# Sparse attention over four chosen heads: where the softmax denominators and head gates are applied, and which engine copies the transposed exponentials

## The chip, the cores and the metric

The kernel runs on one core of a Trainium2 chip. The metric is the device time of one execution in microseconds (us), lower is better. Engines run in order, each on its own list of instructions, and meet only at semaphores: PE (TensorE, matrix multiply), DVE (VectorE), ACT (ScalarE), POOL (GpSimd) and SP (SyncE, here only a DMA queue).

## The reference, cut to what matters

Two blocks run over x of shape (2, 1024, 256): cross attention, a mixture of experts, cross attention again, and at the end a self attention in which only 4 of 16 heads are computed for each batch element. The change touches that last stage alone.

```python
def _L1_ffn_ref(x, Wq, bq, Wk, bk, Wv, bv, Wr, br, Wo, bo):
    ...
    dist = softmax(mean(x @ Wr + br, axis=1))
    top_vals, top_idx = top_k(dist, 4)
    sparse = zeros_like(dist).at[..., top_idx].set(top_vals)
    g = take_along_axis(softmax(sparse, axis=1), top_idx)   # one gate per batch element and head
    ...
    Qk, Kk, Vk = Q[idx] * g, K[idx] * g, V[idx] * g
    scores = einsum('bksd,bktd->bkst', Qk, Kk) / sqrt(64)
    attn = softmax(scores, axis=-1)
    out = einsum('bkst,bktd->bksd', attn, Vk)
    return out @ Wo + bo
```

The gates of Q and K go into the scale of the scores. The gate of V and the softmax denominator are one factor for each row (token) and head, and they may be multiplied in anywhere behind the exponential.

## The kernel before, in words

Everything is float32. A tile t is 128 of the 2048 tokens, so there are 16 tiles (NT), 8 for each batch element; a tile has 4 heads k, and a head's scores are a 128 x 1024 matrix against all keys of the batch element. Every engine's list is written out by hand as a function body(t) called for each tile: tiles 0, 1, 6, 7, 8, 14 and 15 are unrolled, and the others run in loops of two tiles (steps, L53, with UNIT_TILES). The engines meet at semaphores whose names begin with e_.

For one head, before the change:

- PE makes the scores, s_make (L1457): four matmuls of 512 columns, two for each half n of the keys (high and low part of the keys), into psS[k % 2].
- DVE takes the row maximum, maxima (L1155 and the small L1157 that scales and negates it).
- ACT computes the exponential with the row sum as a by-product, exp (L737), from psS into probs_e[k % 2], which the profile calls b_all.
- DVE inverts the sum and multiplies the whole 128 x 1024 matrix by inverse and gate, scale (L1138 and L1140). That sets e_pn.
- PE waits for e_pn and transposes eight 128 x 128 blocks into psP (L1185). There is one psP, so the copies of the head before must be through (e_pT).
- ACT copies psP in two halves to probsT_e, pT_copy (L743, the profile says kblk).
- For heads 1 and 3, PE multiplies the values by the transposed probabilities of the pair, 32 matmuls that use 64 columns of the array each (L1501), into psB.

For each tile once: ACT copies psB to oT_e (L748), PE multiplies by the output weights (out_y, L1472), DVE adds the bias and then x (y_add, L1163, L1165), and SP writes the tile out (L403). For tile t + 2 PE makes the queries (q_make, L1417), ACT and DVE split them into high and low part (q_copy L711, q_low L1109), and POOL sends them across partitions by DMA (q_across, L572, L446, L567). On ACT q_copy stands between the transposed copies of heads 2 and 3; on DVE q_low stands last in the tile. On PE the order for each head is: first half of the scores of the head two further on, wait for e_pn, transposes, second half of those scores.

## Time and profile before

| what | value |
| --- | --- |
| median of 3 runs | 884.69 us (882.73 to 887.59) |
| the profiled execution | 882.75 us, its span 881.0 us |
| busy share of the span | PE 86%, DVE 60%, ACT 47%, POOL 38% |
| last stage, from the first transposes of tile 0 to the end of the span | 642.6 us to 881.0 us |
| granted TensorE clock, mean of the span | 0.949 |

All numbers below come from the profiled execution, which is at the low end of the three runs. A row of a grouped view names the line of the kernel, the engine, the operation, output and inputs with their shapes, and the count; behind the bar stand busy time and mean duration, and behind the second bar the idle time in front of them with what ended it. The matmul ends are modelled, so a busy PE isn't a PE at its peak: the chain of waits, which counts each instruction only until the next one starts, gives the pace. The program's names stand for buffers that several stages share: b_all is probs_e, kblk is probsT_e or values, experts is any small buffer in the arena.

### The profile page before, as it was taken

The numbers are of one execution on the slowest core, as the hardware profiler recorded it, in microseconds if no ns is written. First come the engines' busy times: TensorE is split into PE (matmuls) and PEld (weight loads), VectorE is DVE, ScalarE is ACT, GpSimd is POOL, SyncE is SP. The second block draws the span as 40 slices with busy tenths as digits, with TensorE's granted clock in tenths as the row PEclk, the third lists the DMA queues.
The fourth block names the chain that finished last, engine by engine and source line by source line (L and its number), as shares of the span: only waits on it lengthen the run. The fifth ranks groups of instructions, "written<-read, shape, count | busy, mean of one in ns | idle before, by whom it ended". The sixth has DMA issues, their size and how long they took to land.

```text
span 881.0 us, 17846 instructions
## 1 busy us (share of the span) xinstructions
PE 760.1 (86%) x5803; PEld 623.8 (71%) x5804; DVE 524.3 (60%) x1228; ACT 409.8 (47%) x850; POOL 333.5 (38%) x373
## 2 busy tenths in 40 slices
PE   5899973599999999999966888738889999999997
PEld 4577642499999999999954666525567777777775
DVE  3788855333333333333324999865477878787874
ACT  1465631133333333333312556543367777777774
POOL 2353421535555555555423988624200101010100
PEclk9999977699999999999985999968999999999999
DMA  7980046012222222222227377204400000000000
GB/s 212 379 297 1 1 144 244 25 25 36 36 36 37 37 38 37 36 36 38 33 38 173 80 183 168 44 0 103 101 4 22 16 21 16 22 16 21 14 22 13
DMA packets 78650, 61.83 MB, mean 70 GB/s; under 512 B 46432, under 2 KB 72624, under 8 KB 78480
## 3 DMA queue, kind: packets, MB, share of 16 engines
q1 hardware_dynamic: 65936, 44.69, 17.2%
q0 software_dynamic: 12576, 16.55, 10.7%
q8 instruction: 25, 0.41, 0.2%
q14 instruction: 17, 0.14, 0.1%
q10 hardware_dynamic: 96, 0.04, 0.0%
HBM read 43.40 MB, written 11.57 MB: 62 GB/s over the span
## 4 chain that ended last, share of the span: by engine, by line
PE 56%; DVE 15%; issue 11%; ACT 8%; POOL 4%; DMA 3%; DVEq 1%; ACTq 0%; SPq 0%; POOLq 0%
PE psS L1372 15%; PE psB L1388 14%; PE psP L1185 5%; PE psB L1501 3%; PE psS L1457 3%; DVE q_lo_r L1109 2%; ACT b_all L737 2%; ACT q_r L711 2%; ACT kblk L743 2%; PE psA L1226 2%; PE psS L1244 2%; DVE b_all L1140 2%; PE psA L1185 2%; DVE experts L884 2%; PE psP L1442 2%
## 5 line engine op out<-in xcount | busy, mean ns | idle before, releaser
L1372 PE MATMUL psS<-hT,kblk 128*128 128x128 f32 x1248 | 148.2, 278 | 1.3 <-issue 0.9
L1372 PEld LDWEIGHTS psS<-hT,kblk 128*128 128x128 f32 x1248 | 144.7, 194 | 2.0 <-issue 1.1
L1388 PE MATMUL psB<-experts,hid 128*128 x624 | 141.2, 380 | 0.8 <-DVE y_sb L1037 0.8
L1388 PEld LDWEIGHTS psB<-experts,hid 128*128 128x128 f32 x624 | 115.7, 190 | 15.2 <-issue 1.2
L532 POOL DMA_INDIRECT d_x<-y_sb,carry x39 | 63.1, 1619 | 119.5 <-DVE y_sb L1041 119.5
L308 ACT COPY kblk<-experts 128x1024 f32 x39 | 40.8, 1046 | 125.9 <-PE psS L1372 121.1
L743 ACT COPY kblk<-psP 128x512 f32<-128x512 f32 x128 | 68.7, 589 | 57.5 <-PE psP L1185 57.2
L1155 DVE TENSOR_REDUCE experts<-psS 128x1 f32<-128x1024 f32 x64 | 78.3, 1224 | 26.9 <-PE psS L1457 25.1
L308 DVE COPY kblk<-experts 128x1024 f32 x39 | 27.1, 696 | 112.1 <-PE psS L1372 111.2
L1457 PE MATMUL psS<-keys_r,q_r 128*128 128x512 f32 x256 | 86.5, 431 | 2.5 <-ACT b_all L737 2.0
L737 ACT ACTIVATE b_all<-psS,experts 128x1024 f32<-128x1024 f32 x64 | 76.8, 1209 | 12.9 <-DVE experts L1157 12.4
L1185 PEld LDWEIGHTS psP<-ident,b_all 128*128 128x128 f32 x512 | 56.9, 140 | 31.0 <-DVE b_all L1140 9.6
L1185 PE MATMUL psP<-ident,b_all 128*128 128x128 f32 x512 | 68.1, 276 | 12.2 <-DVE b_all L1140 9.8
L572 POOL TENSOR_TENSOR pool_scratch<-minus_half 128x1 f32<-128x1 f32 x16 | 3.1, 194 | 191.7 <-DVE q_lo_r L1109 191.7
L518 POOL DMA_INDIRECT hn<-d_h,row_i x39 | 48.7, 1248 | 18.0 <-issue 11.3
L1185 PE MATMUL psA<-ident,hn 128*128 128x128 f32 x142 | 29.3, 289 | 28.2 <-DVE hn L811 12.8
L1140 DVE TENSOR_SCALAR b_all<-b_all,experts 128x1024 f32<-128x1024 f32 x64 | 52.0, 813 | 2.3
L1037 DVE TENSOR_TENSOR y_sb<-psB,b_all 128x256 f32<-128x256 f32 x39 | 16.5, 424 | 61.1 <-PE psB L1388 57.4
L461 POOL TENSOR_TENSOR experts<-experts 128x512 f32<-128x512 f32 x32 | 40.8, 1274 | 31.5 <-ACT experts L607 31.5
L1052 DVE TENSOR_SCALAR hid<-psS,b1T 128x128 f32<-128x128 f32 x156 | 44.0, 344 | 10.9 <-issue 7.7
L1185 PEld LDWEIGHTS psA<-ident,hn 128*128 128x128 f32 x142 | 17.3, 143 | 44.7 <-issue 37.1
L1457 PEld LDWEIGHTS psS<-keys_r,q_r 128*128 128x128 f32 x256 | 40.0, 190 | 10.2 <-ACT b_all L737 4.8
(223 smaller groups left out, 1376.2 us busy)
## 6 DMA issues: line engine op xcount, KB each, us to landing
experts<-L_ffn_w SPq DMA_DIRECT2D x16, 1024.0 KB, 12.8
experts<-fside_Bx16xSxS SPq DMA_DIRECT2D x16, 512.0 KB, 4.4
keys_r<-keys_r POOLq DMA_DIRECT2D x16, 256.0 KB, 4.2
d_h<-hid SPq DMA_DIRECT2D x8, 256.0 KB, 3.3
d_x<-X SPq DMA_DIRECT2D x8, 256.0 KB, 3.5
q_r<-q_lo_r POOLq DMA_DIRECT2D x32, 64.0 KB, 2.3
out<-X SPq DMA_DIRECT2D x16, 128.0 KB, 1.7
X<-x SPq DMA_DIRECT2D x1, 1536.0 KB, 10.1
```

The lines of the kernel that those rows point to most:

```text
L308: copy(w1_now[:, c, :], experts[:, bass.ds(e, 1), c * F:(c + 1) * F].rearrange("p o n -> p (o n)")).then_inc(done, 1)
L518: pool.indirect_dma_start(out=hn[:, j % 2, :], out_offset=None, in_=d_h, in_offset=bass.IndirectOffsetOnAxis(ap=row_i[:, j:j + 1], axis=0))\
L532: pool.indirect_dma_start(out=d_x, out_offset=bass.IndirectOffsetOnAxis(ap=add_to_i[:, j:j + 1], axis=0), in_=y_sb[:, j % 2, :], in_offset ...
L737: act.activation(probs_e[:, k % 2, :], psS[:, k % 2, :], ACT.Exp, bias=mx_e[:, k % 2, 1:2], scale=score_scale[:, r // TB, 0, k:k + 1], acc ...
L743: act.copy(probsT_e[:, k % 2, half * TB // 2:(half + 1) * TB // 2, :], psP[:, half * 512:(half + 1) * 512].rearrange("p (c n) -> p c n", c ...
L1052: last = dve.tensor_scalar(hid_T[:, r % 2, f, :], psS[:, r % 2, f * P:(f + 1) * P], b1T[:, bass.ds(e * FC + f, 1)], 0.0, ALU.add, ALU.max)
L1140: dve.tensor_scalar(probs_e[:, k % 2, :], probs_e[:, k % 2, :], sum_e[:, k % 2, 1:2], chosen[:, r // TB, k:k + 1], ALU.mult, ALU.mult).the ...
L1155: dve.tensor_reduce(mx_e[:, k % 2, 0:1], psS[:, k % 2, :], AX, ALU.max).then_inc(G["e_mx"], 1)
L1185: return pe.transpose(dst, src, ident[0:n, 0:n])
L1372: last = pe.matmul(psS[:, r % 2, f * P:(f + 1) * P], w1_now[:, c, f * P:(f + 1) * P], hT[:, r % 2, c, :], start=c == 0, stop=c == KC - 1)
L1388: last = pe.matmul(psB[:, 0:D], hid_T[:, r % 2, f, :], experts[:, bass.ds(e, 1), o:o + D].rearrange("p o n -> p (o n)"), start=f == 0, sto ...
L1457: ins = pe.matmul(psS[:, k % 2, n * 512:(n + 1) * 512], q_e[:, r % 2, k % 2, k // 2, :], keys[r // TB][k][:, n * 512:(n + 1) * 512], start ...
```

## The change

It has four parts, all in the last stage.

1. The exponentials are transposed as they come from ACT. scale is gone. PE's transposes wait for e_p, the exponential's own semaphore.
2. Denominators and gates are applied behind the value matmuls. DVE inverts the four sums of a tile in one instruction (sums_inverse). POOL spreads them times the gates to a 128 x 256 tile (row_scales). PE transposes that tile into the second half of psB (row_scaleT, two transposes behind the value matmuls of heads 2 and 3). ACT copies it to SBUF (row_scaleT_copy), and DVE multiplies psB by it while it writes oT_e (oT_scaled), in place of ACT's oT_copy.
3. Each transposed head is copied by ACT (blocks 0 to 3) and DVE (blocks 4 to 7), each half 128 x 512. PE waits for e_pT_act and e_pT_dve.
4. The order is written by pairs of heads. PE: transposes of head 2j, all the scores of the next two heads, transposes of head 2j + 1, query or output matmuls, value matmuls of the pair. ACT's q_copy stands between the exponentials of heads 2 and 3, and DVE's q_low stands ahead of the copy of head 2. The output bias is added to x by POOL (x_with_bias), so that DVE is left with one addition (x_add).

```diff
         mx_e = cut(2, 2)
-        sum_e = cut(2, 2)
-        y_e = cut(D)
+        sum_e = cut(2, RK)
+        rsum_e = cut(2, RK)
+        row_scale_e = cut(D)
+        row_scaleT_e = cut(RK * RD // P, P)
...
-            steps(pool, [(2, NT)], q_across)
+
+            def x_with_bias(t):
+                pool.tensor_tensor(tile_of(t), tile_of(t), bo_all, ALU.add).then_inc(G["e_xb"], 1)
+
+            def row_scales(t, r):
+
+                pool.wait_ge(G["e_rsum"], t + 1)
+                if r >= 1:
+                    pool.wait_ge(G["e_rowsT_ps"], t)
+                pool.tensor_tensor(row_scale_e.rearrange("p (k d) -> p k d", k=RK),
+                                   rsum_e[:, r % 2, :].unsqueeze(2).to_broadcast([P, RK, RD]),
+                                   chosen[:, r // TB, 0:RK].unsqueeze(2).to_broadcast([P, RK, RD]), ALU.mult).then_inc(G["e_rows"], 1)
+
+            def body(t, r):
+                x_with_bias(t)
+                if r + 2 < NT:
+                    q_across(t + 2, r + 2)
+                row_scales(t, r)
+            pool.wait_ge(A["h"], 2 * NG)
+            steps(pool, UNIT_TILES, body)
...
                 act.activation(probs_e[:, k % 2, :], psS[:, k % 2, :], ACT.Exp, bias=mx_e[:, k % 2, 1:2],
-                               scale=score_scale[:, r // TB, 0, k:k + 1], accum_out=sum_e[:, k % 2, 0:1]).then_inc(G["e_p"], 1)
+                               scale=score_scale[:, r // TB, 0, k:k + 1], accum_out=sum_e[:, r % 2, k:k + 1]).then_inc(G["e_p"], 1)
...
-                for half in range(2):
-                    act.copy(probsT_e[:, k % 2, half * TB // 2:(half + 1) * TB // 2, :],
-                             psP[:, half * 512:(half + 1) * 512].rearrange("p (c n) -> p c n", c=TB // 2)).then_inc(G["e_pT"], 1)
-
-            def oT_copy(t, r):
-                act.wait_ge(G["e_oT_ps"], t + 1)
-                act.copy(oT_e, psB[:, 0:D].rearrange("p (c n) -> p c n", c=2)).then_inc(G["e_oT"], 1)
+                if k < 2 and r >= 1:
+                    act.wait_ge(G["e_oT_ps"], 2 * t)
+                elif k >= 2:
+                    act.wait_ge(G["e_oT_ps"], 2 * t + 1)
+                act.copy(probsT_e[:, k % 2, 0:TB // 2, :], psP[:, 0:512].rearrange("p (c n) -> p c n", c=TB // 2))\
+                   .then_inc(G["e_pT_act"], 1)
+
+            def row_scaleT_copy(t, r):
+                act.wait_ge(G["e_rowsT_ps"], t + 1)
+                if r >= 1:
+                    act.wait_ge(G["e_oT"], t)
+                act.copy(row_scaleT_e, psB[:, D:2 * D].rearrange("p (c n) -> p c n", c=2)).then_inc(G["e_rowsT"], 1)
             def body(t, r):
-                    if k == 0 and r >= 1:
-                        oT_copy(t - 1, r - 1)
-                    if k == 2 and r + 2 < NT:
-                        q_copy(t + 2, r + 2)
-
-                    for kk in (k + 1, k + 2) if k % 2 else ():
-                            exp(t, r, kk)
+                if r >= 1:
+                    row_scaleT_copy(t - 1, r - 1)
+                pT_copy(t, r, 0)
+                pT_copy(t, r, 1)
+                exp(t, r, 2)
+                if r + 2 < NT:
+                    q_copy(t + 2, r + 2)
+                exp(t, r, 3)
+                pT_copy(t, r, 2)
+                pT_copy(t, r, 3)
+                if r + 1 < NT:
+                    exp(t + 1, r + 1, 0)
+                    exp(t + 1, r + 1, 1)
...
-            def scale(t, r, k):
-
-                u = t * RK + k
-                dve.wait_ge(G["e_p"], u + 1)
-                dve.reciprocal(sum_e[:, k % 2, 1:2], sum_e[:, k % 2, 0:1]).then_inc(G["e_rsum"], 1)
-                dve.wait_ge(G["e_rsum"], u + 1)
-                dve.tensor_scalar(probs_e[:, k % 2, :], probs_e[:, k % 2, :], sum_e[:, k % 2, 1:2],
-                                  chosen[:, r // TB, k:k + 1], ALU.mult, ALU.mult).then_inc(G["e_pn"], 1)
...
+            def pT_copy(t, r, k):
+                dve.wait_ge(G["e_pT_ps"], t * RK + k + 1)
+                if k < 2 and r >= 1:
+                    dve.wait_ge(G["e_oT_ps"], 2 * t)
+                elif k >= 2:
+                    dve.wait_ge(G["e_oT_ps"], 2 * t + 1)
+                dve.tensor_copy(probsT_e[:, k % 2, TB // 2:TB, :], psP[:, 512:1024].rearrange("p (c n) -> p c n", c=TB // 2))\
+                   .then_inc(G["e_pT_dve"], 1)
+
+            def sums_inverse(t, r):
+                dve.wait_ge(G["e_p"], (t + 1) * RK)
+                if r >= 2:
+                    dve.wait_ge(G["e_rows"], t - 1)
+                dve.reciprocal(rsum_e[:, r % 2, :], sum_e[:, r % 2, :]).then_inc(G["e_rsum"], 1)
+
+            def oT_scaled(t, r):
+                dve.wait_ge(G["e_oT_ps"], 2 * t + 2)
+                dve.wait_ge(G["e_rowsT"], t + 1)
+                if r >= 1:
+                    dve.wait_ge(G["e_y_ps"], t)
+                dve.tensor_tensor(oT_e, psB[:, 0:D].rearrange("p (c n) -> p c n", c=2), row_scaleT_e, ALU.mult).then_inc(G["e_oT"], 1)
+
+            def x_add(t, r):
                 dve.wait_ge(G["e_y_ps"], t + 1)
-                dve.tensor_tensor(y_e, psA[:, D:2 * D], bo_all, ALU.add).then_inc(G["e_y"], 1)
-                dve.wait_ge(G["e_y"], t + 1)
-                dve.tensor_tensor(tile_of(t), y_e, tile_of(t), ALU.add).then_inc(G["e_x"], 1)
+                dve.wait_ge(G["e_xb"], t + 1)
+                dve.tensor_tensor(tile_of(t), psA[:, D:2 * D], tile_of(t), ALU.add).then_inc(G["e_x"], 1)
...
             def body(t, r):
-                for k in range(RK):
-                    unit(t, r, k)
-                    if k == 3 and r + 2 < NT:
-                        q_low(t + 2, r + 2)
-                    if k == 1 and r >= 1:
-                        y_add(t - 1, r - 1)
+                pT_copy(t, r, 0)
+                maxima(t, r, 2)
+                if r >= 1:
+                    oT_scaled(t - 1, r - 1)
+                pT_copy(t, r, 1)
+                maxima(t, r, 3)
+                if r + 2 < NT:
+                    q_low(t + 2, r + 2)
+                pT_copy(t, r, 2)
+                sums_inverse(t, r)
+                if r + 1 < NT:
+                    maxima(t + 1, r + 1, 0)
+                pT_copy(t, r, 3)
+                if r + 1 < NT:
+                    maxima(t + 1, r + 1, 1)
+                if r >= 1:
+                    x_add(t - 1, r - 1)
...
+                for n in range(2):
+                    for keys in (keys_hi, keys_lo):
+                        last = pe.matmul(psS[:, k % 2, n * 512:(n + 1) * 512], q_e[:, r % 2, k % 2, k // 2, :],
+                                         keys[r // TB][k][:, n * 512:(n + 1) * 512], start=keys is keys_hi, stop=keys is keys_lo)
+                last.then_inc(G["e_s_ps"], 1)
...
-            def out_y(t, r):
+                pe.wait_ge(G["e_p"], u + 1)
+                if r * RK + k >= 1:
+                    pe.wait_ge(G["e_pT_act"], u)
+                    pe.wait_ge(G["e_pT_dve"], u)
+                for c in range(TB):
+                    last = transpose(psP[:, c * P:(c + 1) * P], probs_e[:, k % 2, c * P:(c + 1) * P])
+                last.then_inc(G["e_pT_ps"], 1)
+
+            def o_make(t, r, j):
+
+                if j == 0 and r >= 1:
+                    pe.wait_ge(G["e_oT"], t)
+                for c in range(TB):
+                    if c == 0:
+                        pe.wait_ge(G["e_pT_act"], t * RK + 2 * j + 2)
+                    if c == TB // 2:
+                        pe.wait_ge(G["e_pT_dve"], t * RK + 2 * j + 2)
+                    for k in (2 * j, 2 * j + 1):
+                        p0 = k % 2 * RD
+                        last = pe.matmul(psB[p0:p0 + RD, j * P:(j + 1) * P], vals[r // TB][:, c, k * RD:(k + 1) * RD],
+                                         probsT_e[:, k % 2, c, :], start=c == 0, stop=c == TB - 1)
+                last.then_inc(G["e_oT_ps"], 1)
+
+            def row_scaleT(t, r):
+                pe.wait_ge(G["e_rows"], t + 1)
+                for c in range(2):
+                    last = transpose(psB[:, D + c * P:D + (c + 1) * P], row_scale_e[:, c * P:(c + 1) * P])
+                last.then_inc(G["e_rowsT_ps"], 1)
+
+            def y_make(t, r):
                 pe.wait_ge(G["e_oT"], t + 1)
                 for c in range(RK * RD // P):
                     last = pe.matmul(psA[:, D:2 * D], oT_e[:, c, :], wo_e[:, c, :], start=c == 0, stop=c == 1)
                 last.then_inc(G["e_y_ps"], 1)
...
             def body(t, r):
-                for k in range(RK):
-                    u = t * RK + k
-                    s_next(t, r, k, 0)
-                    pe.wait_ge(G["e_pn"], u + 1)
-                    for c in range(TB):
-                    s_next(t, r, k, 1)
-                    if k == 1 and r >= 1:
-                        if r + 1 < NT:
-                            pe.wait_ge(G["e_qlo"], t + 2)
-                        out_y(t - 1, r - 1)
-                    if k == 2 and r + 2 < NT:
-                        if r >= 1:
-                            pe.wait_ge(G["e_y"], t)
+                for j in range(2):
+                    t_make(t, r, 2 * j)
+                    for k in (2 * j, 2 * j + 1):
+                        s_next(t, r, k)
+                    t_make(t, r, 2 * j + 1)
+                    if j == 0 and r + 2 < NT:
+                        if r >= 2:
+                            pe.wait_ge(G["e_x"], t - 1)
                         q_make(t + 2, r + 2)
-                    if k % 2:
-
-                        for c in range(TB):
-                            if c % 4 == 0:
-                                pe.wait_ge(G["e_pT"], 2 * u + 1 + c // 4)
-                            for kk in (k - 1, k):
-                                p0 = kk % 2 * RD
-                                last = pe.matmul(psB[p0:p0 + RD, k // 2 * P:(k // 2 + 1) * P], vals[r // TB][:, c, kk * RD:(kk + 1) * RD],
-                                                 probsT_e[:, kk % 2, c, :], start=c == 0, stop=c == TB - 1)
-                    if k == RK - 1:
-                        last.then_inc(G["e_oT_ps"], 1)
+                    if j == 1 and r >= 1:
+                        if r + 2 < NT:
+                            pe.wait_ge(G["e_qlo"], t + 3)
+                        y_make(t - 1, r - 1)
+                    o_make(t, r, j)
+                row_scaleT(t, r)
...
             steps(pe, UNIT_TILES, body)
-            out_y(NT - 1, NT - 1)
+            pe.wait_ge(G["e_x"], NT - 1)
+            y_make(NT - 1, NT - 1)
```

How this moves instructions on PE, in the loop over tiles: before, the rows from the start of a tile (psS<-keys_r,q_r are scores, psP<-ident,b_all transposes, psA<-experts the output matmuls):

```order
L1457 MATMUL psS<-keys_r,q_r 128x512 [waits e_p]
L1457 MATMUL psS<-keys_r,q_r 128x512
L1481 REGISTER_ALU [waits e_pn]
L1185 MATMUL psP<-ident,b_all 128x128 [waits e_pT]
L1185 MATMUL psP<-ident,b_all 128x128 x7
L1457 MATMUL psS<-keys_r,q_r 128x512 x2
L1455 REGISTER_ALU
L1457 MATMUL psS<-keys_r,q_r 128x512 [waits e_p]
L1457 MATMUL psS<-keys_r,q_r 128x512
L1481 REGISTER_ALU [waits e_pn]
L1185 MATMUL psP<-ident,b_all 128x128 [waits e_pT]
L1185 MATMUL psP<-ident,b_all 128x128 x7
```

The same place on PE in the changed kernel:

```order
L1226 MATMUL psP<-ident,b_all 128x128 [waits e_pT_dve,e_pT_act,e_p]
L1226 MATMUL psP<-ident,b_all 128x128 x7
L1497 MATMUL psS<-keys_r,q_r 128x512 [waits e_p]
L1497 MATMUL psS<-keys_r,q_r 128x512 x3
L1494 REGISTER_ALU
L1497 MATMUL psS<-keys_r,q_r 128x512 [waits e_p]
L1497 MATMUL psS<-keys_r,q_r 128x512 x3
L1226 MATMUL psP<-ident,b_all 128x128 [waits e_pT_dve,e_pT_act,e_p]
L1226 MATMUL psP<-ident,b_all 128x128 x7
```

The transposes moved ahead of the scores, the wait for e_pn became one for e_p, and eight score matmuls now stand together between two groups of transposes.

DVE in the loop before, from the start of a tile (experts<-psS is the maximum, b_all<-b_all the scaling):

```order
L1138 RECIPROCAL experts<-experts 128x1 [waits e_p]
L1140 TENSOR_SCALAR b_all<-b_all,experts 128x1024 [waits e_rsum]
L1154 REGISTER_ALU
L1155 TENSOR_REDUCE experts<-psS 128x1 [waits e_s_ps]
L1157 TENSOR_SCALAR experts<-experts 128x1 [waits e_mx]
```

DVE at the same place in the changed kernel, through the second copy:

```order
L1173 REGISTER_ALU [waits e_pT_ps]
L1176 COPY kblk<-psP 128x512 [waits e_oT_ps]
L1164 REGISTER_ALU
L1165 TENSOR_REDUCE experts<-psS 128x1 [waits e_s_ps]
L1167 TENSOR_SCALAR experts<-experts 128x1 [waits e_mx]
L1186 ISA
L1190 TENSOR_TENSOR experts<-psB,experts 128x256 [waits e_y_ps,e_rowsT,e_oT_ps]
L1171 REGISTER_ALU
L1176 COPY kblk<-psP 128x512 [waits e_oT_ps,e_pT_ps]
```

Reciprocal and scaling of each head made room for a copy out of psP, and the scaling of the finished head outputs stands between the first maximum and the second copy.

## Rows read from the trace of the kernel before

**Rows 1.** Windows: stretch, its length, busy time by engine, granted clock, DMA share.

```profile
700.00:860.00 160.00, 148.37 (x1340) 120.23 (x1340) 127.42 (x241) 117.01 (x226) 21.10 (x44) 1.00 0.08 19
860.00:881.00 21.00, 14.79 (x134) 11.67 (x130) 8.79 (x18) 9.35 (x18) 0.00 (x0) 0.90 0.04 13
```

**Rows 2.** Timeline of PE: start, duration, group; idle before it.

```profile
642.58 1.09 PE L1185 MATMUL psP<-ident,b_all 128*128 128x128 f32 x8 [0.31 <-DVE b_all L1140]
...
747.45 1.09 PE L1185 MATMUL psP<-ident,b_all 128*128 128x128 f32 x8 [0.38 <-DVE b_all L1140]
...
756.83 1.97 PE L1501 MATMUL psB<-kblk,experts 128*64 128x128 f32 x32 [0.38 <-ACT kblk L743]
...
861.96 1.09 PE L1185 MATMUL psP<-ident,b_all 128*128 128x128 f32 x8
...
872.87 3.32 PE L1501 MATMUL psB<-kblk 128*64 128x128 f32 x32 [0.67 <-ACT kblk L743]
```

**Rows 3.** Chain of waits, 744 to 759 us: start, time until the next step, what.

```profile
746.38 0.17 DVE experts L1138
...
746.58 0.82 DVE b_all L1140
...
749.00 0.86 PE psA L1472 x4
749.87 1.90 PE psB L1501 x32
...
752.42 0.87 PE psP L1185 x8
753.29 0.46 PE psS L1457 x2
753.76 0.91 PE psA L1417 x8
```

**Rows 4.** Groups by line, 700 to 860 us, other engines than PE.

```profile
L1155 DVE TENSOR_REDUCE experts<-psS 128x1 f32<-128x1024 f32 x44 | 53.9, 1224 | 16.7 <-PE psS L1457 15.4
L737 ACT ACTIVATE b_all<-psS,experts 128x1024 f32<-128x1024 f32 x44 | 52.8, 1209 | 0.3
L743 ACT COPY kblk<-psP 128x512 f32<-128x512 f32 x88 | 47.3, 589 | 39.6 <-PE psP L1185 39.3
L1140 DVE TENSOR_SCALAR b_all<-b_all,experts 128x1024 f32<-128x1024 f32 x44 | 35.8, 813 | 1.6
L1109 DVE SCALAR_TENSOR_TENSOR q_lo_r<-psA,experts,q_r 64x128 fp32r<-64x128 f32 x44 | 15.3, 348 | 0.5
L711 ACT ACTIVATE q_r<-psA,experts 64x128 fp32r<-64x128 f32 x40 | 14.5, 362 | 3.2 <-PE psA L1417 2.8
L567 POOL DMA_DIRECT2D q_r<-q_lo_r x22 | 11.6, 532 | 0.0
L446 POOL TENSOR_TENSOR pool_scratch<-minus_half 128x1 f32<-128x1 f32 x11 | 8.1, 735 | 0.9
L1163 DVE TENSOR_TENSOR experts<-psA,experts 128x256 f32<-128x256 f32 x11 | 4.6, 417 | 0.0
L572 POOL TENSOR_TENSOR pool_scratch<-minus_half 128x1 f32<-128x1 f32 x11 | 2.1, 188 | 139.7 <-DVE q_lo_r L1109 139.7
```

**Rows 5.** Groups by line over the whole span: reads of PSUM by DVE, and POOL.

```profile
L1124 DVE SCALAR_TENSOR_TENSOR keys_r<-psS,experts,keys_r 64x512 fp32r<-64x512 f32 x16 | 12.0, 750 | 9.9 <-ACT keys_r L727 9.7
L948 DVE COPY logit<-psP 128x128 f32<-128x128 f32 x1 | 0.3, 292 | 10.8 <-PE psP L1320 10.8
L476 POOL TENSOR_TENSOR X<-X,projb 128x256 f32 x10 | 7.8, 778 | 0.0
```

**Rows 6.** Timeline of DVE and ACT around 750 us: both read PSUM at once.

```profile
747.42 1.22 DVE L1155 TENSOR_REDUCE experts<-psS 128x1 f32<-128x1024 f32 x1
749.04 1.23 DVE L1155 TENSOR_REDUCE experts<-psS 128x1 f32<-128x1024 f32 x1
749.53 1.22 ACT L737 ACTIVATE b_all<-psS,experts 128x1024 f32<-128x1024 f32 x1
```

More of the change, by code:

```diff
@@ L1174, in _ @@
             maxima(0, 0, 0)
             maxima(0, 0, 1)
-            scale(0, 0, 0)
             steps(dve, UNIT_TILES, body)
-            y_add(NT - 1, NT - 1)
+            oT_scaled(NT - 1, NT - 1)
+            x_add(NT - 1, NT - 1)
         @block.tensor
@@ L1444, in _ @@
                     last.then_inc(G["e_v_ps"], 1)
-            def s_make(t, r, k, n):
-                u = t * RK + k
-                if n == 0:
-                    if k == 0:
-                        if r in (0, TB):
-                            pe.wait_ge(G[f"e_keys_across{r // TB}"], RK // 2 * 4 * 16)
-                        pe.wait_ge(G["e_qhi"], t + 1)
-                        pe.wait_ge(QA[r % 2], arrivals(t, r, 32))
-                    if r * RK + k >= 2:
-                        pe.wait_ge(G["e_p"], u - 1)
-                for keys in (keys_hi, keys_lo):
-                    ins = pe.matmul(psS[:, k % 2, n * 512:(n + 1) * 512], q_e[:, r % 2, k % 2, k // 2, :],
-                                    keys[r // TB][k][:, n * 512:(n + 1) * 512], start=keys is keys_hi, stop=keys is keys_lo)
-                if n == 1:
-                    ins.then_inc(G["e_s_ps"], 1)
@@ L1508, in _ @@
             for k in range(2):
-                for n in range(2):
-                    s_make(0, 0, k, n)
+                s_make(0, 0, k)
             steps(pe, UNIT_TILES, body)
-            out_y(NT - 1, NT - 1)
+            pe.wait_ge(G["e_x"], NT - 1)
+            y_make(NT - 1, NT - 1)
 def constants():
```

40 lines of the change are left out of this document (17 added, 23 removed).

## The prediction, made before the changed kernel had run

> **What bounds the kernel now.** Only the last stage changes, so I read that stage, in this order: the windows, PE's timeline, the chain of waits, then the groups by line for prices.
>
> The windows [rows 1] show PE busy in 148.4 of 160 us at a granted clock of 1.00 (the 2.4 GHz level). DVE has 127.4, ACT 117.0. It looks as if PE had 7% left. Matmul ends are modelled, though, so this isn't PE's room. The timeline gives the pace: the first transposes of tile 0 start at 642.58, those of tile 15 at 861.96 [rows 2], so a tile takes 219.38 / 15 = 14.63 us. The chain of waits counts an instruction only until the next starts, and so prices PE's groups where PE runs without a wait [rows 3]: 8 transposes 0.87, 2 score matmuls 0.46, 4 output matmuls 0.86, 8 query matmuls 0.91, 32 value matmuls 1.90. A tile has four groups of transposes, sixteen score matmuls, two groups of value matmuls: 4 x 0.87 + 8 x 0.46 + 0.86 + 0.91 + 2 x 1.90 = 12.73 us. PE is left waiting for 14.63 - 12.73 = 1.90 us in each tile.
>
> What it waits for stands in the timeline [rows 2]: DVE's scaling (b_all L1140) ahead of the transposes at 642.58 and 747.45, ACT's copy (kblk L743) ahead of the value matmuls of heads 2 and 3 at 756.83. Their idle times of 0.31 to 0.38 count only from the modelled end of the matmul before, so they are too small. The chain shows why DVE is late: reciprocal and scaling together hold up a head from 746.38 to 747.40, 1.02 us, between exponential and transposes [rows 3].
>
> **What the scaling's removal gives.** Four times 0.81 and 0.17 us leave DVE [rows 3, 4], and the 1.02 us leave the path from each exponential to its transposes. The gain is bounded by PE's waiting of 1.90 us in a tile.
>
> **What is added on PE.** Two transposes for the factors: 2/8 of 0.87 is 0.22 us. PE's own work becomes 12.73 + 0.22 = 12.95 us for a tile. The reordering adds no matmul.
>
> **DVE's copy.** Four copies of 128 x 512 out of psP. The trace has no such instruction. A copy of 128 columns took 0.292 [rows 5] and a reduction of 1024 columns 1.224 [rows 4], both out of PSUM. That is 1.04 ns a column, so 0.292 + 384 x 1.04 ns = 0.69 us. The bounds are 0.42 (256 columns with a second input, rows 4) and 0.75 (512 columns with a second input on 64 partitions, rows 5). I take 0.69, which lies next to the row of equal width.
>
> The Trainium skill, "VectorE: DVE Perf Modes", section "Why PSUM operands drop a tier", speaks against this part: a float32 operand in PSUM leaves DVE at its plain rate, while the scaling that goes ran between SBUF buffers. The rows agree, since 1024 columns took 0.813 from SBUF [rows 4] and 1.224 from PSUM. By the SBUF rate a copy would be some 0.4 us and DVE's tile 1.2 us shorter; the sum goes by 0.69 and wouldn't change, as DVE doesn't bound it.
>
> **DVE's whole tile.** Two maxima follow each other at 747.42 and 749.04 [rows 6], so a maximum with its small partner costs 1.62 with what lies between. Then 4 x 1.62 + 4 x 0.69 + q_low 4 x 0.348 + oT_scaled and x_add 2 x 0.42 + reciprocal 0.17 = 11.6 us [rows 3 to 6]. The second addition moved to POOL. DVE would have 1.8 us to spare in a tile of 13.4.
>
> **ACT's tile** loses four copies of 0.59 and keeps the rest. Hidden.
>
> **POOL's tile** gains two additions of 256 columns, 0.78 each [rows 5]. x_with_bias has a whole tile of time. row_scales stands behind q_across on POOL's queue, so it is ready at the end of q_low plus 0.19 + 0.74 + 2 x 0.53 + 0.78 = 2.8 us [rows 4, 5]. PE needs it after DVE's copy of head 2 (0.69), the transposes of head 3 (0.87), the output matmuls (0.86) and the value matmuls (1.90): 4.3 us behind the same point. Hidden, with 1.5 us of cover. If the cover is gone, each us counts in full, because PE's next transposes stand behind row_scaleT.
>
> **What is late next.** New waits stand where PE used to wait for e_pn: transposes of head k now need both copies of head k - 1, and DVE's copy of head 2 is queued behind q_low, which needs ACT's q_copy, which is queued behind the exponential of head 2, which is queued behind ACT's copy of head 1. This closes a ring with PE's transposes of head 1 and head 3. Off PE: the transposes' own latency 1.09 - 0.87 = 0.22 [rows 2, 3], copy 0.59, exponential 1.21, q_copy 4 x 0.362 = 1.45, q_low 4 x 0.348 = 1.39, copy 0.69 [rows 4], and five hand-overs of about 0.03 (746.38 + 0.17 to 746.58, rows 3): 5.7 us. On PE, from the transposes of head 3 to those of head 1 in the next tile: 0.87 + 0.86 + 1.90 + 0.22 + 0.87 + 4 x 0.46 + 0.87 = 7.43 us. The ring takes 13.13 us, PE's own work 12.95. They are nearly tied. A tie in a hand-written order isn't met exactly, and PE's waits that remain showed 0.31 to 0.38 us each [rows 2]. I allow one of 0.3: a tile takes **13.4 us**.
>
> **The sum,** against the profiled execution of 882.75 us (span 881.0 and 1.75 around it): 15 tiles x (14.63 - 13.4) = 18.4. The first transposes follow the exponential directly, 1.0. The end: no scaling ahead of the last transposes, but factor transposes, ACT's copy of them and DVE's multiplication before the last output, where one ACT copy stood. These about cancel, I take 0. In all 19.4, which gives 863.3. That execution stands 1.9 below the median of the runs, 884.69, so for a median I expect 884.69 - 19.4 = 865.3, rounded to **865 us**.
>
> One more term is in the range alone: in the last 21 us the granted clock was 0.90, and 32 value matmuls took 3.32 us, against 1.97 in the middle [rows 1, 2]. PE had been waiting before them. If it waits less there, 1.35 us more are won.
>
> **The rivals.**
>
> 1. The ring is covered after all, and PE runs through: 12.95 us a tile. 15 x 1.68 = 25.2, and 1.0, and 1.35 at the end: 27.6, so 857. For it: DVE and ACT get lighter by 1 us or more in a tile. Against it: the ring's own length. Chance 0.10.
>
> 2. DVE becomes the bound. Its list is in order, and most of its new instructions carry two or three waits and a register instruction in front. The 1.62 for a maximum holds 0.15 of such time already [rows 6]. If each of some 17 instructions costs 0.15 more, DVE's tile is 11.6 + 2.6 = 14.2 us. 15 x 0.43 and 1.0: 7.5, so 877. For it: copies wait behind maxima and PE's transposes behind copies, so DVE's spare time isn't free to move. Chance 0.14.
>
> 3. No change: the scaling's wait is replaced by the wait for the second copy in full, and a tile stays at 14.6. Only the first tile's 1.0 is won, 884. For it: PE's order now has eight score matmuls in one piece, so the exponentials of two heads come late together. Against it: the maxima need only their own head's scores, and the ring above has no term left that is worth 1.2 us. Chance 0.06.
>
> 4. Slower, by one mechanism: ACT and DVE read psP at the same time and share its bandwidth. It decides from the point where DVE's tile passes 14.63, that is where a copy takes 0.69 + (14.63 - 11.6) / 4 = 1.45 us. At 1.6 us DVE's tile is 15.3, 15 x 0.65 more and 1.0 less: 8.8 us slower, 893. Against it: the maximum at 749.04 read PSUM while the exponential at 749.53 did, and took 1.23, the mean being 1.224 [rows 4, 6]. Chance 0.04.
>
> **How the numbers follow.** The forecast has 0.66, with its own range of 860 to 870, which is a tile of 13.1 to 13.75 us. A measurement of this kernel can tell about 0.5%, 4.4 us. Faster by more than that: forecast, rivals 1 and 2, 0.90. Within: rival 3 and the weak side of rival 2, 0.06. Slower: 0.04. The range of 856 to 877 takes in the forecast, rival 1 and rival 2, which also covers a copy of 0.42 to 0.75: with 0.42 nothing but the ring gets shorter by 0.27, with 0.75 it gets longer by 0.06.
>
> **What would show it in the profile of the changed kernel.** The distance between the first transposes of two tiles, 13.4 us. No idle PE time that ends with a scaling. The 128 x 512 copy on DVE at 0.69 us, and the maximum still at 1.22. PE's remaining waits at the transposes of head 3 (for DVE's copy of head 2) or the scores of the tile to come (for the exponential of head 3), and none at row_scaleT. POOL's small addition L446, 0.735 beside DVE's scaling and alike in shape to L572 with 0.188 [rows 4], back near 0.2. The Trainium skill, "SBUF — State Buffer", section on terms, says that DVE and GpSimd lock a shared port pair for a whole instruction; by that rule too the long one goes with the scaling. The forecast is wrong if DVE shows no idle time in the stage, if PE waits at row_scaleT, or if the copy takes over a us.

## The result, and the profile after

The changed kernel takes **863.39 us** (median of 4 runs, 862.39 to 864.40). Beside it on the same chip the kernel before took 883.71 (4 runs, 882.71 to 887.59). The ratio is 0.977, with a 95% interval of 0.974 to 0.980. The forecast was 865 in a range of 856 to 877. The profiled execution is the one of 862.39 us, with a span of 860.7.

The page gives the span, and each engine's busy time with its share and its instructions:

```profile
span 860.7 us, 18048 instructions
...
PE 755.8 (88%) x5835; PEld 629.1 (73%) x5836; DVE 504.9 (59%) x1180; ACT 377.4 (44%) x786; POOL 346.2 (40%) x405
```

The windows of the last stage answer [rows 1]: start and end, length, busy time of PE, PEld, DVE, ACT, POOL, then granted clock, DMA share and GB/s.

```profile
700.00:850.00 150.00, 148.47 (x1411) 127.09 (x1410) 114.88 (x208) 98.04 (x187) 28.29 (x62) 1.00 0.08 19
840.00:861.00 21.00, 15.18 (x154) 12.42 (x152) 9.60 (x17) 8.55 (x15) 0.61 (x1) 0.97 0.06 20
```

PE stays full and the other two got lighter. The pace is in PE's timeline (start, duration, group, idle before it), which answers [rows 2]. The first and third line are the first transposes of tile 0 and of tile 15, the second is a group of head 3 in between, and the last is the final group of value matmuls.

```profile
642.31 1.09 PE L1226 MATMUL psP<-ident,b_all 128*128 128x128 f32 x8 [1.99 <-ACT b_all L759]
...
758.75 1.06 PE L1226 MATMUL psP<-ident,b_all 128*128 128x128 f32 x8
...
843.13 1.04 PE L1226 MATMUL psP<-ident,b_all 128*128 128x128 f32 x8
...
853.38 1.97 PE L1529 MATMUL psB<-kblk 128*64 128x128 f32 x32
```

(843.13 - 642.31) / 15 = **13.39 us a tile**, against 14.63. The idle times that ended with a scaling or with an ACT copy in [rows 2] are gone in the middle of the stage. The chain of waits between 745 and 760 answers [rows 3]: start, us, what.

```profile
745.51 0.87 PE psP L1226 x8
746.38 0.87 PE psA L1542 x4
747.25 1.90 PE psB L1529 x32
749.14 0.37 PE psB L1226 x2
749.51 0.87 PE psP L1226 x8
750.39 1.85 PE psS L1497 x8
752.24 0.87 PE psP L1226 x8
753.11 0.89 PE psA L1458 x8
754.00 1.90 PE psB L1529 x32
755.90 1.02 PE psP L1226 x8
756.93 1.92 PE psS L1497 x8
758.85 0.97 PE psP L1226 x8
```

Where scaling and reciprocal stood between PE's pieces, every piece is now PE's. One tile, from the transposes of head 3 at 745.51 to those at 758.85, is 13.34 us.

The groups by line from 700 to 850 answer [rows 4]: line, engine, operation, tile, count, busy time and mean ns, idle time before and what ended it.

```profile
L759 ACT ACTIVATE b_all<-psS,experts 128x1024 f32<-128x1024 f32 x46 | 55.6, 1208 | 6.7 <-DVE experts L1167 6.4
L1165 DVE TENSOR_REDUCE experts<-psS 128x1 f32<-128x1024 f32 x45 | 54.5, 1212 | 2.1 <-PE psS L1497 1.1
...
L1176 DVE COPY kblk<-psP 128x512 f32<-128x512 f32 x45 | 31.0, 688 | 17.8 <-PE psP L1226 17.5
L768 ACT COPY kblk<-psP 128x512 f32<-128x512 f32 x45 | 26.2, 583 | 46.9 <-PE psP L1226 46.5
...
L1137 DVE SCALAR_TENSOR_TENSOR q_lo_r<-psA,experts,q_r 64x128 fp32r<-64x128 f32 x40 | 14.0, 350 | 12.3 <-ACT q_r L733 11.8
```

DVE and ACT now wait mostly for PE. The factors' path is in the timeline of POOL and PE: the small addition behind q_across, the factor tile, and the two transposes that read it.

```profile
744.78 0.19 POOL L449 TENSOR_TENSOR pool_scratch<-minus_half 128x1 f32<-128x1 f32 x1
...
746.00 0.63 POOL L595 TENSOR_TENSOR experts<-experts 128x256 f32<-128x256 f32 x1
...
749.08 0.44 PE L1226 MATMUL psB<-ident,experts 128*128 128x128 f32 x2
```

**Where the time went.** The spans differ by 881.0 - 860.7 = 20.3 us, in four pieces. The tiles: 15 x (14.63 - 13.39) = 18.6. The first tile, from its first score matmuls (637.47 before, 638.26 after) to its first transposes (642.58 and 642.31 [rows 2]): 5.11 against 4.05, 1.06. The end, from the first transposes of tile 15 to the end of the span: 19.04 against 17.57, 1.47. The stage thus won 21.1. It began 0.79 later, and the clock did that, not the change. Both kernels come out of the same idle time at 466 (466.01 and 466.04), but the transposes of 497.66 in before start at 498.89 in after; of these 1.23 us 0.79 are left at the last stage. The windows from 466 to 490, in a stage with the same code (before, then after), show the granted clock at 0.69 and 0.55:

```profile
466.00:490.00 24.00, 19.19 (x104) 13.85 (x106) 14.56 (x32) 8.01 (x15) 12.73 (x13) 0.69 0.59 124
```

```profile
466.00:490.00 24.00, 19.93 (x98) 14.20 (x99) 13.40 (x30) 6.60 (x13) 11.50 (x13) 0.55 0.53 112
```

### The profile page after: what moved, and what is told of

Same layout as the page of the kernel before. It is cut to its first block, busy times and chain, and to the rows that moved or that the text cites. A ratio compares the mean times of both kernels' runs of the same rounds, so it can differ in the third digit from the quotient of the medians.

```text
span 860.7 us, 18048 instructions
## 1 busy us (share of the span) xinstructions
PE 755.8 (88%) x5835; PEld 629.1 (73%) x5836; DVE 504.9 (59%) x1180; ACT 377.4 (44%) x786; POOL 346.2 (40%) x405
## 4 chain that ended last, share of the span: by engine, by line
PE 69%; DVE 11%; issue 9%; POOL 4%; DMA 3%; ACT 2%; DVEq 1%; ACTq 0%; SPq 0%; POOLq 0%
PE psS L1413 16%; PE psB L1429 14%; PE psP L1226 8%; PE psB L1529 7%; PE psS L1497 7%; PE psA L1267 2%; PE psS L1285 2%; PE psA L1226 2%; DVE experts L912 2%; PE psA L1542 2%; PE psS L1469 2%; PE psP L1483 1%; PE psA L1458 1%; POOL experts L464 1%; DMA hn<-d_h,row_i 1%
## 5 line engine op out<-in xcount | busy, mean ns | idle before, releaser
L1497 PE MATMUL psS<-keys_r,q_r 128*128 128x512 f32 x256 | 68.1, 408 | 0.6 <-issue 0.6
L768 ACT COPY kblk<-psP 128x512 f32<-128x512 f32 x64 | 37.3, 583 | 64.4 <-PE psP L1226 64.0
L1176 DVE COPY kblk<-psP 128x512 f32<-128x512 f32 x64 | 44.0, 688 | 28.1 <-PE psP L1226 27.7
L1497 PEld LDWEIGHTS psS<-keys_r,q_r 128*128 128x128 f32 x256 | 44.6, 189 | 11.5 <-ACT b_all L759 3.5
```

The source lines that it names most:

```text
L1497: last = pe.matmul(psS[:, k % 2, n * 512:(n + 1) * 512], q_e[:, r % 2, k % 2, k // 2, :], keys[r // TB][k][:, n * 512:(n + 1) * 512], star ...
```

## The experiments

"Tile" below is the distance from the first transposes of one tile to those of the next, in the middle of the stage, where after has 13.43 and before 14.71 in the loops; in the unrolled tiles 6 and 7 it is 13.35 and 14.64. The ring is the prediction's closed path through PE's transposes of heads 1 and 3, ACT and DVE. Cover is the time by which a path may grow before PE waits for it. Ratios are to the kernel before on the same chip, with 95% intervals.

### What the parts of the change are worth

**Only the scaling away.** In the kernel before, the scaling and all use of its factors is left out:

```diff
-                for what, kk in ((maxima, k + 2), (scale, k + 1)) if k % 2 else ((scale, k + 1), (maxima, k + 2)):
...
+                if k + 2 < RK:
+                    maxima(t, r, k + 2)
...
-                    pe.wait_ge(G["e_pn"], u + 1)
+                    pe.wait_ge(G["e_p"], u + 1)
```

> The kernel before, with the scaling of the exponentials left out and nothing put in its place (denominators and gates are missing from the output); PE waits for the exponential, order and copies as before. Theory A (the wait for the scaling was the loss, the rest of the change is neither here nor there): PE keeps its own work of 12.73 us and the passages between groups that cost it about 0.4 in the changed kernel, so a tile takes about 13.2 to 13.4 us, and the whole some 865 us. Rival B (pairs and shared copies are needed too, since both copies on ACT, 1.07 us, stand in the ring of waits): a tile stays at 13.9 us or more, the whole at 872 us or more.

Measured: 870.80 us, ratio 0.989 (0.984 to 0.995), tile 14.05. That is rival B's tile: the removal alone gives 0.66 us, half of the 1.28 that the change gives in the loops. PE then waits for ACT's copies instead (in its timeline 0.38 idle at the value matmuls of heads 2 and 3, and 0.24 to 0.33 at the transposes of one head).

**The shared copy away.** In the changed kernel ACT copies both halves:

```diff
+                act.copy(probsT_e[:, k % 2, TB // 2:TB, :], psP[:, 512:1024].rearrange("p (c n) -> p c n", c=TB // 2))\
+                   .then_inc(G["e_pT_dve"], 1)
...
             def pT_copy(t, r, k):
-                dve.wait_ge(G["e_pT_ps"], t * RK + k + 1)
...
+                pass
```

> The changed kernel, with both halves of each transposed head copied by ACT. Theory A (near tie): the ring of waits through PE, ACT and DVE is only 0.15 to 0.2 us shorter than PE's own tile, and it gets longer by 1.07 - 0.59 = 0.48 at head 1's copy and by a few tenths at head 2's, whose copies now stand behind the exponential of head 3: a tile of 13.8 to 14.1 us instead of 13.39, the whole 870 to 875 us. Rival B (PE alone sets the pace with real cover): 13.4 us a tile, within 1 us of the changed kernel's 863.4.

Measured: 868.44 us, ratio 0.986 (0.982 to 0.990), tile 13.89. Sharing the copies is worth 0.46 us a tile here, as theory A had it; the whole stayed 1.6 below its range. PE now waits at the scores for an exponential (0.30 idle in its timeline), and ACT's exponentials stand behind its copies.

**The scaling back.** In the changed kernel DVE scales the exponentials again, before the transposes, and the factor tile is gone; pairs and shared copies stay:

```diff
+                dve.tensor_scalar(probs_e[:, k % 2, :], probs_e[:, k % 2, :], rsum_e[:, k % 2, 0:1],
+                                  chosen[:, r // TB, k:k + 1], ALU.mult, ALU.mult).then_inc(G["e_pn"], 1)
...
-                pe.wait_ge(G["e_p"], u + 1)
+                pe.wait_ge(G["e_pn"], u + 1)
```

> The changed kernel, with the scaling of each head's exponentials back on DVE ahead of the transposes (order by pairs and shared copies stay, factor tile and its transposes are gone). DVE was busy 10.3 us in a tile and gets 3.9 us more, 14.2, and 1.02 us stands again between exponential and transposes in the ring of 13.2. Theory A: a tile of 14.6 to 15.5 us, the whole 882 to 896 us, so that pairs and shared copies alone win nothing. Rival B (the order by pairs is what won, the scaling fits into DVE's idle time): under 14.0 us a tile, under 873 us.

Measured: 881.67 us, ratio 0.999 (0.997 to 1.001), tile 14.6 to 14.7. PE's timeline shows one tile's four groups of transposes, two waiting for the scaling and one for DVE's copy:

```profile
747.40 1.09 PE L1233 MATMUL psP<-ident,b_all 128*128 128x128 f32 x8 [0.36 <-DVE b_all L1180]
750.19 1.03 PE L1233 MATMUL psP<-ident,b_all 128*128 128x128 f32 x8
754.31 1.09 PE L1233 MATMUL psP<-ident,b_all 128*128 128x128 f32 x8 [0.29 <-DVE b_all L1180]
757.80 1.06 PE L1233 MATMUL psP<-ident,b_all 128*128 128x128 f32 x8 [0.55 <-DVE kblk L1172]
```

The order by pairs and the shared copies win nothing while the scaling stands in the path. Two causes are mixed in this run: the 1.02 us between exponential and transposes is back, and DVE, which now has the scaling and the copies, is busy for 141.45 of the 150 us from 700 to 850, against 119.22 before. No run separates them.

**Scaling away and copies shared, in the order of before.** The kernel of the first experiment, with DVE copying the second half behind its wait for the transposes (the factors are left out):

```diff
+                dve.wait_ge(G["e_pT_ps"], t * RK + k + 1)
+                dve.tensor_copy(probsT_e[:, k % 2, TB // 2:TB, :], psP[:, 512:1024].rearrange("p (c n) -> p c n", c=TB // 2))\
+                   .then_inc(G["e_pT_dve"], 1)
```

> The kernel before without scaling (denominators and gates missing, as in the first run), and with each transposed head copied by ACT and DVE in halves; PE's order, and the places of q_copy and q_low, are those of before. The first run had 14.05 us a tile, the changed kernel 13.42 in its loops. Theory A (the shared copies are the rest of the gain, as undoing them cost 0.47 us in a tile): 13.5 us or less a tile, the whole 860 to 865 us. Rival B (the places of q_copy and q_low between the copies and exponentials are the rest): a tile of 13.8 to 14.0 us, 867 to 871 us.

Measured: 864.23 us, ratio 0.980 (0.976 to 0.983), tile 13.74. That lies between the two theories. The shared copies took 0.31 off the tile of 14.05. What is left to 13.43 is another 0.31, and the changed kernel does the factors' transposes as well: against the run with the factors away (13.22, below), which leaves them out too, the new order is worth 0.52. The chain of this run names it: PE's query matmuls, ACT's copies of the query, ACT's copy of psP, and only then the value matmuls.

```profile
745.13 0.91 PE psA L1418 x8
746.04 0.02 issue
746.06 0.36 ACT q_r L711
...
747.57 0.59 ACT kblk L742
748.17 0.04 issue
748.21 1.97 PE psB L1507 x32
```

In the chain of after this piece is missing. There ACT's copy of psP for head 1 stands ahead of the copies of the query.

### How near the ring and PE's own list are

**Factors away.** The changed kernel without factor tile, its transposes and its copy (the multiplication becomes a copy):

```diff
-                row_scales(t, r)
...
-                    row_scaleT_copy(t - 1, r - 1)
...
-                row_scaleT(t, r)
```

> The changed kernel without denominators and gates: no factor tile on POOL, none of its two transposes on PE (0.37 us in the chain), no copy of them on ACT; DVE copies psB in place of multiplying it. Its output lacks the factors. Theory A (PE's own list is the tile): 13.39 - 0.37 = 13.02 us if nothing else is near; with the ring only 0.15 to 0.2 us shorter, 13.2. The whole 857.5 to 860.5 us. Rival B (the ring sets the pace already): 13.35 us or more, the whole above 862.

Measured: 858.91 us, ratio 0.975 (0.971 to 0.980), tile 13.22. PE lost a piece of 0.37 and the tile lost 0.21. The chain shows why: the transposes behind the value matmuls, which took 0.87 behind the factors' transposes, now take 1.03.

```profile
742.93 1.90 PE psB L1523 x32
744.83 1.03 PE psP L1220 x8
745.86 1.84 PE psS L1491 x8
```

The first 128-column matmuls behind the 64-column value matmuls pay about 0.15 us, whoever they are. So the factors' transposes cost 0.21 to 0.22 of their own, as forecast.

**0.8 us more in the ring.** Two unused multiplications on DVE between q_low and the copy of head 2:

```diff
+                for i in range(2):
+                    dve.tensor_tensor(y_sb[:, i, :], bo_all, bv_all[:, 0:D], ALU.mult)
                 pT_copy(t, r, 2)
```

> The changed kernel with two unneeded DVE multiplications of 128 x 256 (about 0.8 us together) between q_low and the copy of head 2, results unused. DVE was idle 3.1 us in a tile of 13.4. Theory A (near tie: DVE's copy of head 2 ended at 758.60, PE's transposes of head 3 started at 758.75): only 0.15 to 0.2 us is cover, so a tile takes 13.9 to 14.1 us. Rival B (PE sets the pace, DVE's 3.1 us idle time is cover): 13.4 us. Rival C (DVE's idle time counts, whatever its place): up to 13.5.

Measured, in one execution: 869.45 us, tile 14.20. The two multiplications move DVE's copy by 0.78 (746.16 to 746.94), 0.77 of it arrive, which is a little above theory A's range, and PE's wait stands where the forecast put it:

```profile
747.77 1.06 PE L1228 MATMUL psP<-ident,b_all 128*128 128x128 f32 x8 [0.57 <-DVE kblk L1176]
```

DVE had been idle for 3.1 us in each tile of after, and its cover at this place is 0.01 in the loops. In the unrolled tiles 6 and 7 it is 0.04 (14.09 after 13.35).

**1.09 us less in the ring.** From tile 2 on, DVE computes the low part of one head's query instead of four:

```diff
-                for k in range(RK):
+                for k in range(RK) if r < 2 else (RK - 1,):
```

> The changed kernel with q_low cut from four DVE instructions to one (1.44 to 0.35 us; the low parts of three quarters of the queries are stale, so the output is off). The ring gets 1.09 us shorter, PE's list is the same. Theory A (PE's own list with its passages is 13.2 to 13.3 us, and the ring's tie costs the rest): a loop tile of 13.2 to 13.3 us in place of 13.43, the whole 1.5 to 3.5 us less. Rival B (the ring set the pace all along, as 0.8 us more of it cost 0.77): 12.95 us, PE's own work by the prediction, and 7 us less in all. Rival C: no change at 13.4.

Measured: 861.74 us, ratio 0.974 (0.971 to 0.978), tile 13.35. Only 0.08 us a tile comes back, and only in the loops: the unrolled tiles take 13.35 in both kernels. That is a little above theory A's range and far from rival B. With the ring cut by 1.09, what is left is PE's own list: 13.35, not 12.95.

**The factor tile later.** Five unused multiplications on POOL ahead of row_scales, which put it off by 3.45 us in this run (740.82 to 744.27):

```diff
+                for unused in (y_sb[:, 0, :], y_sb[:, 1, :], hn[:, 0, :], hn[:, 1, :], hT_flat[:, 0, :]):
+                    pool.tensor_tensor(unused, bo_all, bv_all[:, 0:D], ALU.mult)
```

> The changed kernel with five unneeded POOL multiplications of 128 x 256 ahead of row_scales in each tile, about 0.6 us each, 3.1 us. The factor tile was ready at 746.63, PE's transposes of it started at 749.08: cover of 2.45 us (the prediction said 1.5). Theory A: 3.1 - 2.45 = 0.6 to 0.7 us more in a tile, 14.0 us, with PE now waiting at the factor transposes. By the prediction's cover of 1.5: 1.6 us more, 15.0. Rival B (POOL slows DVE beside it, or is slowed): DVE's durations would change.

Measured, in one execution: 880.50 us, tile 14.45 to 14.5 for the most part, with the wait at the factors' transposes:

```profile
744.92 0.44 PE L1229 MATMUL psB<-ident,experts 128*128 128x128 f32 x2 [0.94 <-POOL experts L598]
```

In after the factor tile is ready at 746.63 and read at 749.08, a cover of 2.45. 3.45 - 2.45 = 1.00, and most tiles grew by 1.02 to 1.07 (unrolled: 14.40 after 13.35). The multiplications took 0.7 each, not 0.6, hence 14.45 for the expected 14.0. Three tiles of the loops took 14.8; there PE stood another 0.3 behind the factors' transposes without a wait that the profile names. DVE's copy (0.688) and maximum (1.212) kept their durations, so rival B fails. The cover is real and finite, and each us behind it counts in full.

### Trying to get further

**Scores later.** The score matmuls of head 3, which stood with those of head 2 ahead of the transposes of head 1, move behind these; the second half of the tile stays:

```diff
-                    for k in (2 * j, 2 * j + 1):
-                        s_next(t, r, k)
+                    s_next(t, r, 2 * j)
+                    if j == 1:
+                        s_next(t, r, 3)
                     t_make(t, r, 2 * j + 1)
+                    if j == 0:
+                        s_next(t, r, 1)
```

> The changed kernel with one change of place on PE: the scores of head 3 move from ahead of the transposes of head 1 to behind them, so that the ring (transposes of head 1, copy, exponential, q_copy, q_low, copy, transposes of head 3) starts 0.92 us earlier in the tile, with the same instructions. Theory A (the ring's near tie still costs PE 0.1 to 0.2 us in a tile): 13.2 to 13.3 us a tile in place of 13.39, the whole 860.5 to 862.5 us. Rival B (PE never waits): 13.39 us, 863.4. Rival C (the maximum and exponential of head 3 come 0.9 us later and become late themselves): slower, 13.5 us or more.

Measured: 859.85 us, ratio 0.976 (0.974 to 0.979), the same as the changed kernel; tile 13.41 to 13.50. In it, from the transposes of head 2 to those of head 3 it is 2.78 (2.92 in after), but from those of head 0 to those of head 2 it is 6.63 to 6.72 (6.48 in after), because the transposes of head 1 now meet the copies of head 0. What one half wins, the other gives back. Theory A fails.

**Value product turned round.** The exponentials' transposes become the left operand, so tokens lie on the 128 partitions, the factors are applied as a row of 4 for each token, and the head outputs are transposed behind that, in the order of the run before:

```diff
-                        last = pe.matmul(psB[p0:p0 + RD, j * P:(j + 1) * P], vals[r // TB][:, c, k * RD:(k + 1) * RD],
-                                         probsT_e[:, k % 2, c, :], start=c == 0, stop=c == TB - 1)
+                        last = pe.matmul(psB[:, k * RD:(k + 1) * RD], probsT_e[:, k % 2, c, :],
+                                         vals[r // TB][:, c, k * RD:(k + 1) * RD], start=c == 0, stop=c == TB - 1)
```

> A version of the value product turned round: the transposed exponentials are the loaded operand (128 columns), the values of one head the moving one (64 columns), so 32 matmuls for a tile in place of 64, the output has tokens on its partitions, the factor is one number a row and head, DVE applies it out of PSUM without a factor tile, and the two transposes turn the scaled output instead of the factors. The order is that of the run with late scores. Theory A (PE's list sets the tile; a load of 128 columns takes 0.109 us, so a pair takes 16 x 0.109 = 1.74 us in place of 1.90, and the passages from 64 to 128 columns, 0.15 us each, are gone): 12.7 to 12.9 us a tile, the whole 852 to 857 us. Rival B (the loads don't overlap so well with matmuls of 64 columns): a pair takes 1.9 us or more, 13.2 us or more a tile. Rival C (the ring closes it): 13.2.

Measured: 907.93 us, ratio 1.032 (1.029 to 1.035), tile 16.39. The theory fell by a miscount of mine. PE's timeline shows 32 instructions for a pair of heads where the code has 16 matmuls, since each float32 matmul appears as two, at 0.11 us each:

```profile
749.62 3.68 PE L1520 MATMUL psB<-experts,kblk 128*128 128x64 f32 x32
```

The value product in after has the same 32 in 1.90 us. There two halves of 64 columns run side by side (their starts lie 7 ns apart), which the turned form gives up.

**The same in fp32r.** Transposed exponentials and values are kept in fp32r, which rounds them (queries and keys are in fp32r from the start; not everything is float32), and nothing else differs from the run before:

```diff
+        vals0_r = sb("vals0_r", [P, TB, RK * RD], F32R)
...
+            over.append(sb(f"over_kblk{l}", [P, KC * B * HC * M], F32R))
```

> The turned value product (tokens on partitions), with transposed exponentials and values in the rounded 32-bit format that the score matmuls use (fp32r), so that each matmul is one record in place of two. In the run before, a pair's value product had 32 records of 0.11 us, 3.52 us, and a tile took 16.4. With 16 records: 1.76 us if the loads of 128 columns set the pace as before, so 16.4 - 3.5 = 12.9 us a tile, the whole 854 to 857 us, unless the rounding makes the result unfit. Rival: these matmuls of 64 columns go slower than their loads, 2.1 us or more a pair (the score matmuls, 512 columns, take 0.23 each), and the whole stays above 863.

Measured: **849.17 us** (5 runs, 848.53 to 852.76), ratio 0.963 (0.960 to 0.966), tile 12.94. The chain of one tile:

```profile
728.69 0.93 PE psP L1223 x8
729.62 0.92 PE psS L1494 x4
730.54 1.01 PE psP L1223 x8
731.56 0.93 PE psS L1494 x4
732.49 0.89 PE psA L1455 x8
733.38 1.71 PE psB L1525 x16
...
736.95 0.22 PE psB L1223 x2
```

A pair of heads takes 16 instructions and 1.71 us, and the transposes of factored outputs 0.22 instead of 0.37. This is faster than both kernels. Its tile is the expected one; its total is lower than the range, and part of that isn't its own. The stage, from the first score matmuls to the end of the span, is 847.4 - 634.71 = 212.7 us, against 222.4 in after and 243.5 before. The other 3.5 us lie ahead of it, where the granted clock rose sooner in the profiled execution:

```profile
466.00:490.00 24.00, 16.74 (x128) 12.05 (x126) 16.89 (x37) 9.54 (x17) 15.13 (x16) 0.90 0.60 125
```

That isn't this kernel's own. The profiled executions of five other kernels here have 0.86 to 0.90 in this window, all with the same code there. The turned product in float32, the slowest of all, is one of them:

```profile
466.00:490.00 24.00, 16.74 (x120) 12.04 (x124) 16.81 (x38) 9.28 (x17) 14.86 (x16) 0.89 0.62 129
```

## Why the prediction was right

**The bound and the removal.** What went was the wait for scaling and reciprocal, as forecast. With the scaling back, the time is back (0.999). The size of the bound was wrong: PE didn't wait 1.90 us in a tile before, but about 1.5. The chain of before has a piece between the value matmuls of 749.87 and the transposes of 752.42 that neither [rows 3] nor the sum of 12.73 has:

```profile
751.76 0.66 PE psS L1457 x2
```

Two score matmuls directly behind value matmuls take 0.66, not the 0.46 that the prediction gave to all. That happens twice in a tile (the chain of the run with before's order, scaling away and shared copies has 0.66 behind both groups), so PE's list before was 12.73 + 2 x 0.20 = 13.13, and its waiting 14.63 - 13.13 = 1.50. The edits don't add up one by one, either: 0.66 for the removal alone, 0.31 more with shared copies, 0.31 more with the new order (0.52 of gain less 0.21 for the factors), and nothing for the last two while the scaling stays.

**The tile.** Forecast 13.4, measured 13.39, but two terms behind it were mis-sized and made up for each other: that the number is so near is luck. PE's own work was put at 12.95 and is 13.35 (the run with the short ring). The pieces of the chain, against my prices from [rows 3], give the difference: factors' transposes 0.37 for 0.22, the transposes behind the value matmuls 1.02 for 0.87, and the two groups of scores 1.94 + 1.85 (in that run) for 3.68. The first two are the passages from the 64-column value matmuls to 128-column ones. The trace of before had priced them, at 0.20 each, in the row above, and with it the forecast would have been 13.13 + 0.22 = 13.35, which is the list as measured. In exchange the "one wait of 0.3" that I allowed is too large: the ring costs 0.08, and only in the loops.

**The ring.** Forecast 13.13 long, and the right one: its place took 0.77 of 0.78 us. With next to no cover its length is 13.43 in the loops, where it sets the pace, and in the unrolled tiles 14.09 - 0.78 = 13.31, just below PE's list. The forecast's factors' piece of 0.22 is 0.37 there, which makes 13.28. The remaining 0.15 in the loops, 0.03 outside them, has no single row. "Nearly tied" was right, for other lengths of both.

**Prices.** DVE's copy: forecast 0.69, measured 0.688. The maximum stayed at 1.212 against 1.224 [rows 4], so two readers of PSUM at once cost nothing here, and rival 4 has no ground. POOL's small addition fell from 0.735 to 0.19, and the experiments test it: with the scaling back in the changed kernel it is 0.741 on average, with the scaling gone from the kernel before 0.188. The groups of POOL by line, first with the scaling back, then before's order without it:

```profile
L449 POOL TENSOR_TENSOR pool_scratch<-minus_half 128x1 f32<-128x1 f32 x10 | 7.4, 741 | 0.8
```

```profile
L446 POOL TENSOR_TENSOR pool_scratch<-minus_half 128x1 f32<-128x1 f32 x10 | 1.9, 188 | 0.8
```

With the scaling back, such an addition ran from 741.66 to 742.40 and a scaling beside it from 741.54 to 742.35. The Trainium skill, "SBUF — State Buffer", section "Terms", has the rule of a port pair that DVE and GpSimd share and lock, and these runs agree with it.

**DVE's whole tile.** Forecast 1.8 us to spare, measured (150 - 114.88) / 11.2 tiles = 3.1. The 1.62 for a maximum with its small partner held waiting: where the next instruction is ready, a maximum in after starts 1.37 before it. It changed nothing, since rival 2 would have needed DVE full.

**POOL.** Cover of 1.5 us forecast, 2.45 measured, of which 0.55 is the small addition.

**First tile and end.** 1.0 forecast, 1.06 measured. The end, put at zero, gave 1.47. The last 32 value matmuls took 1.97 instead of 3.32 [rows 2], 1.35 of it, the clock term that stood only in the range. The granted clock of the last 21 us is 0.97, was 0.90 [rows 1].

**The sum.** 18.6 + 1.06 + 1.47 - 0.79 = 20.3 for a forecast of 19.4. Rival 1 (12.95) fails since PE's list is 13.35 long; rival 2 since DVE idles; rival 3 since no wait took the scaling's place.

## What to carry to other kernels

Price an engine's own list group by group with what stands ahead of each, from a whole tile of the chain without gaps: a group is cheap or dear by its neighbour, and here one row that was passed over, twice a tile, made 0.4 us of 13. An engine's idle share tells nothing of its cover at one place: DVE idled 3.1 us a tile and could bear no more than 0.04 between q_low and a copy. What an edit is worth depends on the others: shared copies and new order gave nothing beside the scaling, and sharing the copies 0.31 to 0.46 us without it.

## What the runs showed of the hardware

- A float32 matmul appears as two instructions on PE, a float32 transpose and an fp32r matmul as one. In the turned layout a pair of heads takes 32 x 0.11 = 3.52 us in float32, and 16 instructions in 1.71 us in fp32r.
- Value matmuls that use 64 columns of the array each run in pairs side by side, 32 in 1.90 us. The step from them to 128-column matmuls costs 0.15 us at transposes (1.02 for 0.87, 0.37 for 0.22) and 0.20 at score matmuls (0.66 for 0.46). In the turned float32 layout, which has no such step, the transposes at the same place take 0.88.
- After 11 us without PE work (up to 466), the granted clock came back at different moments in executions of the same code: 0.69, 0.55 and 0.90 on average from 466 to 490. Groups of 8 matmuls with wqo took 2.05 to 2.08 us at the low level and 1.06 to 1.16 at the high one. That moves a span by some 3 us, as much as the smaller experiments here: with the short ring, three executions with a mean clock of 0.944 took 861.35 to 862.67 us, and one with 0.956 took 857.41.
